# The last edge stage's leftover list filled in two parts, and the table stage one tile deeper

### What is the reference?

```python
edge_index = jnp.stack([src, dst])
h = jnp.maximum(_layernorm(x, axis=-1), 0.0)
x = x + _L0_gnn_ref(h, src, dst, W_self, b_self, W_neigh, gamma, beta, alpha)
h = jnp.maximum(_layernorm(x, axis=-1), 0.0)
x = x + _L1_gnn_ref(h, edge_attr_4, edge_attr_8, edge_index, W_up0, ..., W_out1)

# L0: deg, agg = segment_sum(1, dst), segment_sum(x[src], dst)
#     h = x @ W_self + b_self + (agg / max(deg, 1)) @ W_neigh
#     layer norm, gamma, beta, leaky relu, + x
# L1: x0, x1 = node_feats @ W_up0, W_up1          (the "up" products, a table in DRAM)
#     w1..w4 = mlp(edge_feats); gather x0, x1 by sender; products with edge_attrs
#     segment_sum by receiver; @ W_out0, W_out1
```

### What does the change do?

`fill_list` gets a first and a last unit. The first stage fills `left_d` for the first min(5, all) flagged units, a count that VectorE writes into `meta_row`; the call between the edge stages starts there. `e_step` multiplies a tile two steps behind its transposition rather than one, with three PSUM banks and three SBUF slots for the transposed tile where there were two. ScalarE's `e_step` loop over register-indexed tiles becomes a straight run of steps with constant addresses, and its `hold` is gone. TensorE's was a straight run already.

```diff
+SOON = 5
...
-        meta_row = sb("meta_row", [1, NG + 4 + 5 * P], I32)
+        meta_row = sb("meta_row", [1, NG + 6 + 5 * P], I32)
...
+        FIRST = LIST + 4 * P
...
-        h2T_t, up_t = carve(rows_in_work.rearrange("p a b -> p (a b)"), [(2, D), (2, D)])
+        h2T_t, up_t = carve(rows_in_work.rearrange("p a b -> p (a b)"), [(3, D), (2, D)])
...
-            def fill_list(n, left, pos_i, number, copied, filled):
-
-                n_units = pool.value_load(meta_row[0:1, UNITS + n:UNITS + n + 1], min_val=0, max_val=NG)
-                with pool.If(n_units > 0):
-                    with pool.Fori(0, n_units) as u:
+            def fill_list(n, left, pos_i, number, copied, filled, first, last):
+
+                done = 0 if first is None else pool.value_load(meta_row[0:1, first:first + 1], min_val=0, max_val=NG)
+                n_units = pool.value_load(meta_row[0:1, last:last + 1], min_val=0, max_val=NG)
+                with pool.If(n_units - done > 0):
+                    with pool.Fori(done, n_units) as u:
...
             load_records(bx, left_b, 0, rec_b, 1, 0)
             pool.sem_inc(bl_turn, 1)
             pool.sem_inc(dl_turn, 1)
+            fill_list(1, left_d, pos_d.bitcast(I32), ids_i, s_four[1], s_scattered[1], None, FIRST + 1)
             pool.wait_ge(bx.rec_in, 16)
             barrier(pool, 1)
...
-            fill_list(1, left_d, kept_pos, kept_ids, s_four[1], s_scattered[1])
+            fill_list(1, left_d, kept_pos, kept_ids, s_four[1], s_scattered[1], FIRST + 1, UNITS + 1)
...
-            def e_step(n, s, r):
-
-                if has(n, 2):
-                    act.wait_ge(e_upc, n - 1)
-                    act.dma_start(table1[bass.ds((n - 2) * P, P), :], up_t[:, s, :]).then_inc(e_out[s], 16)
-                if has(n):
+            def e_step(n):
+
+                if 0 <= n - 3 < NT:
+                    m = n - 3
+                    act.wait_ge(e_upc, m + 1)
+                    act.dma_start(table1[m * P:(m + 1) * P, :], up_t[:, m % 2, :]).then_inc(e_out[m % 2], 16)
+                if n < NT:
                     act.wait_ge(e_T, n + 1)
-                    if has(n, 2):
-                        act.wait_ge(e_up, n - 1)
-                    nc.scalar.activation(h2T_t[:, s, :], psum[:, s, :], ACT.Copy).then_inc(e_Tc, 1)
-                if has(n, 1):
-                    act.wait_ge(e_up, n)
-                    act.wait_ge(c_scale, n * 20)
-                    if has(n, 1, least=3):
-                        act.wait_ge(e_out[1 - s], (r - 1 + s) * 16)
-                    hold(act)
-                    nc.scalar.activation(up_t[:, 1 - s, :], psum[:, 4 - s, :], ACT.Identity,
-                                         scale=scale2[:, bass.ds(n - 1, 1)]).then_inc(e_upc, 1)
-
-            rounds(act, e_step, NT + 2)
+                    if n >= 3:
+                        act.wait_ge(e_up, n - 2)
+                    nc.scalar.activation(h2T_t[:, n % 3, :], psum[:, n % 3, :], ACT.Copy).then_inc(e_Tc, 1)
+                if 0 <= n - 2 < NT:
+                    m = n - 2
+                    act.wait_ge(e_up, m + 1)
+                    act.wait_ge(c_scale, (m + 1) * 20)
+                    if m >= 2:
+                        act.wait_ge(e_out[m % 2], m // 2 * 16)
+                    nc.scalar.activation(up_t[:, m % 2, :], psum[:, 3 + m % 2, :], ACT.Identity,
+                                         scale=scale2[:, m:m + 1]).then_inc(e_upc, 1)
+
+            for n in range(NT + 3):
+                e_step(n)
...
+                    setup.link(nc.vector.tensor_scalar(meta_row[0:1, FIRST + n:FIRST + n + 1], rank[0:1, NG - 1:NG],
+                                                       float(SOON if n else 0), None, ALU.min))
...
-            def e_step(n, s, r):
+            def e_step(n):
...
-                if has(n, 1):
-                    pe.wait_ge(e_Tc, n)
-                    if has(n, 3):
-                        pe.wait_ge(e_upc, n - 2)
+                if n >= 2:
+                    t = n - 2
+                    pe.wait_ge(e_Tc, t + 1)
+                    if t >= 2:
+                        pe.wait_ge(e_upc, t - 1)
```

More of the change, by code:

```diff
@@ L556, in fill_list @@
                 pool.nop()
-            fill_list(0, left_b, pos_b.bitcast(I32), ids_i, s_four[0], s_scattered[0])
+            fill_list(0, left_b, pos_b.bitcast(I32), ids_i, s_four[0], s_scattered[0], None, UNITS)
             def load_records(x_, left, row, rec, n, c):
@@ L1437, in _ @@
             pe.wait_ge(b_kept, NT + 1)
-            def e_step(n, s, r):
-                if has(n):
+            def e_step(n):
+                if n < NT:
                     pe.wait_ge(c_h2, n + 1)
-                    if has(n, 2):
-                        pe.wait_ge(e_Tc, n - 1)
+                    if n >= 3:
+                        pe.wait_ge(e_Tc, n - 2)
                     h = big[:, n * D:(n + 1) * D]
-                    nc.tensor.transpose(psum[:, s, 0:P], h[:, 0:MUL], ident[:, :])
+                    nc.tensor.transpose(psum[:, n % 3, 0:P], h[:, 0:MUL], ident[:, :])
                     for m in range(3):
-                        last = nc.tensor.transpose(psum[:, s, (m + 1) * P:(m + 2) * P], h[:, MUL + m::3], ident[:, :])
+                        last = nc.tensor.transpose(psum[:, n % 3, (m + 1) * P:(m + 2) * P], h[:, MUL + m::3], ident[:, :])
                     last.then_inc(e_T, 1)
-                if has(n, 1):
-                    pe.wait_ge(e_Tc, n)
-                    if has(n, 3):
-                        pe.wait_ge(e_upc, n - 2)
+                if n >= 2:
[3 more added lines that the diff above has]
+                        pe.wait_ge(e_upc, t - 1)
                     for m in range(4):
-                        last = nc.tensor.matmul(psum[:, 4 - s, m * MUL:(m + 1) * MUL],
-                                                h2T_t[:, 1 - s, m * P:(m + 1) * P], w_up[:, min(m, 1), :],
+                        last = nc.tensor.matmul(psum[:, 3 + t % 2, m * MUL:(m + 1) * MUL],
+                                                h2T_t[:, t % 3, m * P:(m + 1) * P], w_up[:, min(m, 1), :],
                                                 start=True, stop=True)
                     last.then_inc(e_up, 1)
-            for n in range(NT + 1):
-                e_step(n, n % 2, n // 2)
+            for n in range(NT + 2):
+                e_step(n)
             barrier(pe, 2)
```

### What does the profiler show before the change?

One profiled execution on the slowest core, in us unless ns is written; L12 is line 12 of the kernel. 1 busy time (PEld: TensorE's weight loads), 2 busy tenths in 40 slices (PEclk: granted clock), 3 DMA queues, 4 the chain that ended last, 5 costly groups with the idle time before them and its releaser, 6 DMA issues.

```text
span 2748.9 us, 63565 instructions
## 1 busy us (share of the span) xinstructions
PE 2535.2 (92%) x17687; PEld 1359.4 (49%) x17687; DVE 1825.4 (66%) x4147; ACT 1214.1 (44%) x3246; POOL 1831.8 (67%) x1874
## 2 busy tenths in 40 slices
PE   6998999898998889888976999999999999999998
PEld 3443444444444444444465555555555555555554
DVE  5762001133344556777870999999999999999996
ACT  3444666666666666666654222222222222222222
POOL 1013777777777777777734777777777777777773
PEclk9998999999989998999998999999999999999999
DMA  8776889888999999999963777778887887878785
GB/s 272 238 239 206 246 236 243 243 252 255 257 263 264 271 269 270 280 283 286 295 201 131 216 210 213 211 214 212 212 214 211 213 211 213 212 212 213 211 213 116
DMA packets 334921, 634.04 MB, mean 231 GB/s; under 512 B 100756, under 2 KB 155653, under 8 KB 334760
## 3 DMA queue, kind: packets, MB, share of 16 engines
q0 software_dynamic: 156816, 467.31, 62.5%
q1 hardware_dynamic: 111432, 124.17, 14.9%
q10 hardware_dynamic: 66640, 42.18, 5.0%
HBM read 487.39 MB, written 146.08 MB: 230 GB/s over the span
## 4 chain that ended last, share of the span: by engine, by line
PE 67%; DMA 8%; issue 8%; POOL 7%; ACT 3%; DVE 2%; ACTq 2%; POOLq 1%; SPq 0%; DVEq 0%
PE psum L1536 14%; PE psum L1557 9%; PE psum L1510 7%; PE psum L1569 7%; PE psum L1547 7%; PE psum L1407 6%; PE psum L1393 5%; PE psum L1364 4%; PE psum L1334 3%; PE psum L1381 3%; POOL rows_alone L620 3%; DMA rows_alone<-table,src_idx 3%; POOL work L620 3%; DMA work<-in_x 1%; DMA work<-table,src_idx 1%
## 5 line engine op out<-in xcount | busy, mean ns | idle before, releaser
L620 POOL DMA_INDIRECT work<-table,src_idx x784 | 786.6, 1003 | 283.6 <-issue 223.4
L620 POOL DMA_INDIRECT rows_alone<-table,src_idx x784 | 777.1, 991 | 290.4 <-issue 217.5
L1536 PE MATMUL psum<-late,big 64*128 64x512 f32 x1568 | 392.5, 618 | 0.1
L1407 PE MATMUL psum<-net 128*128 128x256 f32 (+1 forms) x1176 | 372.4, 439 | 1.7 <-ACT net L798 1.0
L1251 DVE TENSOR_TENSOR big<-psum,rows_alone 128x768 f32<-128x768 f32 x392 | 370.8, 946 | 0.0
L1251 DVE TENSOR_TENSOR big<-psum,work 128x768 f32<-128x768 f32 x392 | 370.6, 945 | 0.0
L1186 DVE TENSOR_SCALAR deg<-late 128x1 f32<-128x1 f32 x49 | 7.5, 154 | 532.0 <-DMA late<-acc 528.6
L1557 PE MATMUL psum<-big 128*32 128x256 f32 x4704 | 289.7, 379 | 0.0
L1407 PEld LDWEIGHTS psum<-net 128*128 128x128 f32 (+1 forms) x1176 | 201.8, 198 | 123.6 <-issue 106.4
L914 ACT ACTIVATE big<-psum 128x128 f32<-128x128 f32 x98 | 27.2, 278 | 503.7 <-PE psum L1510 449.6
L1557 PEld LDWEIGHTS psum<-big 128*32 128x32 f32 x4704 | 152.9, 110 | 184.6 <-issue 117.3
(11 more groups left out here) (217 smaller groups left out, 3500.4 us busy)
## 6 DMA issues: line engine op xcount, KB each, us to landing
acc<-work POOLq DMA_DIRECT2D x98, 256.5 KB
hidden<-net ACTq DMA_DIRECT2D x98, 256.0 KB
big<-hidden SPq DMA_DIRECT2D x196, 128.0 KB
out<-big POOLq DMA_DIRECT2D x98, 256.0 KB
acc<-late SPq DMA_DIRECT2D x50, 256.5 KB, 4.3
out<-late SPq DMA_DIRECT2D x50, 256.0 KB, 6.8
late<-acc SPq DMA_DIRECT2D x49, 256.5 KB
work<-in_x SPq DMA_DIRECT2D x49, 256.0 KB, 3.0
```

Source lines behind the costliest of these rows:

```text
L620: nc.gpsimd.indirect_dma_start(rows[s][:, j * D:(j + 1) * D], None, table, bass.IndirectOffsetOnAxis(ap=src_idx[s][:, j:j + 1], axis=0)).t ...
L1407: nc.tensor.matmul(psum[:, 5 + n, 0:HALF], w, h, start=True, stop=True).then_inc(net_layer[n], 1)
L1536: nc.tensor.matmul(psum[:, 2 * i2 + a, :], h3_in[part, s, i2 * P:(i2 + 1) * P], w4_sb[part, :], start=True, stop=True).then_inc(x_.weights, 1)
```

### What were the times without the change?

| what | before |
|---|---|
| median of three runs, us | 2751.2 |
| the profiled execution's own time, us | 2750.4 |
| its span, us | 2748.9 |
| TensorE, VectorE, ScalarE, GpSimd busy, share of the span | 92%, 66%, 44%, 67% |
| last row add of the first edge stage landed, us from the start | 1392.8 |
| indirect DMAs of `fill_list` into `left_d`, four for each flagged unit | 36 |
| first of them issued, last one landed, us from the start | 1402.2, 1486.2 |
| from one L876 copy to the next in ScalarE's loop, us | 1.86 |
| last instruction of the first stage on TensorE; first work after the barrier, us | 239.3; 244.7 |
| last table1 store issued by ScalarE, first work after the second barrier, us | 1493.0; 1502.1 |
| granted TensorE clock, mean, share of 2.4 GHz | 0.955 |

### Faster or slower?

The edit saved 0.52% of the run time.

| | before | changed |
|---|---|---|
| median of six runs, us | 2747.13 | 2733.67 |
| lowest to highest, us | 2743.49 to 2752.38 | 2727.47 to 2736.96 |
| profiled execution's span, us | 2748.9 | 2731.9 |
| granted TensorE clock, mean | 0.955 | 0.956 |

The ratio is 0.9948 with a 95% interval of 0.9932 to 0.9964: 14.3 us less (9.9 to 18.7 of 2747.1).

The account below looks back on a forecast made before the run. The prediction took GpSimd's drain, with ScalarE's and TensorE's chain nearly as long, to bound the second barrier. GpSimd off the path 5.2 plus table stage 6 made 11 us: 2751.2 - 11 = 2740 us, between 2731 and 2749.

Parts of the forecast that it names:

- Two chains of nearly one length: Second barrier: GpSimd's drain ends at 1502.1 us, TensorE's at 1496.9; taking work off GpSimd alone brings little more than its drain.
- Five units cost nothing in the first stage: First stage: five units at 10.8 us take 54 us, GpSimd busy until 227, inside a stage ending at 244.7.
- the 18 us that would have made the kernel slower: First stage: units take 18 us each, first barrier held to 265 us, 20 us late, 2760 us; slower by over 0.3%: 0.04.
- GpSimd was to be done 43 us sooner: Between the edge stages: with five units moved, GpSimd is done some 43 us sooner, drain included, and leaves the path.
- GpSimd off the path is worth 5.2 us: Second barrier: it opens with table1's stage, at 1496.9 us at the latest, a gain of 5.2 us.
- The table stage gives 6 us: Table stage: without ScalarE's register work some 44 looped tiles give back up to 0.21 us each, 9 us, counted as 6.
- the third that was struck off: Table stage: two slots stay for stores and a copy waited 1.07 us for one, so two thirds of 9 us count.
- The deeper pipeline brings little: Table stage: the added depth itself brings little, since ScalarE and not TensorE sets the 1.86 us of a tile.

### Why was the prediction right, and where its sizes were off?

**Main cause of the measured outcome.** Two chains of nearly one length ended at the second barrier: GpSimd's list, records and drain at 1502.1 us, and ScalarE's table stage at 1495.1. The change shortened both, and neither alone was worth what the two are. With the list in two parts alone the kernel took 8.5 us less (3.6 to 13.7), with the table stage changed alone 1.9 us less (interval from 5.2 less to 1.1 more), with both 14.3 us less (9.9 to 18.7). The intervals of the first and the third overlap; what parts them is that with the list in two parts and ScalarE's loop kept the runs took 2736.9 to 2742.0 us, and with ScalarE's steps straight, still one step deep, 2729.5 to 2734.6. The prediction had the two chains as its frame and said 11 us less, 2740 us; measured were 2733.7 us. Of the 6.3 us between, 4.1 are its starting value, 2751.2 us from three runs where six gave 2747.1; the other 2.2 are its terms, both too small.

**Five units cost nothing in the first stage: right.** It had 10.8 us a unit from the one unit seen there, and an end at 227 us in a stage that ends at 244.7. They came 10.7 us apart, not the 18 us that would have made the kernel slower; GpSimd's drain began at 224.0 us and was over at 227.7, 18.6 us before the barrier opened. The six profiled executions put SyncE's drain, the last at that barrier, at 245.4 to 246.4 us with the units and 244.7 to 244.9 without. But from GpSimd's `left_b` copy, which precedes the units, to that drain it was 94.6 to 95.4 us with them and 94.6 and 95.0 without, so at most 0.8 us can be theirs. What moved the earlier part wasn't found. Between the edge stages GpSimd was to be done 43 us sooner; it was 42.0 (1460.1 against 1502.1 us).

**GpSimd off the path is worth 5.2 us: mis-sized.** The prediction let TensorE's drain record, begun at 1490.7 us and 6.2 us long, hold the barrier to 1496.9, and so took 5.2 off the 1502.1 us. With the list in two parts alone the barrier opened at 1490.2 us, 2.1 us before the end of TensorE's record, and with ScalarE's drain. In the changed kernel VectorE was at work behind the barrier at 1486.67 us, while TensorE's record runs to 1481.9 + 6.2 = 1488.1. In the kernel before, ScalarE was through with its drain at 1495.3 us, so the term is 1502.1 - 1495.3 = 6.8 us. Its sign and cause stand.

**The table stage gives 6 us: mis-sized, 10.4 measured** (105.9 to 95.5 us from first copy to drain). The prediction took ScalarE's shorter idle time, 0.21 us a tile, for 9 us and struck a third off for the two store slots that stay. The saving on each tile was as forecast: 1.86 us became 1.64, 9.7 us over the 44 looped tiles. The loop's price is visible as instructions of ScalarE's queue in the kernel before; the rows give count, least/median/most ns, and first and last start:

```profile
L871 ACTq DMA_DIRECT2D table<-work x49: 337/338/390, 1392.4 to 1493.0; - x49
L871 ACTq FUSED_REGOPS  x44: 51/58/65, 1401.0 to 1489.4; - x44
L871 ACTq MOVE table<-work x44: 29/29/29, 1401.1 to 1489.5; - x44
...
L883 ACTq FUSED_REGOPS  x44: 37/37/37, 1401.9 to 1490.2; - x44
```

These three add 0.12 us a tile, on the engine that sets the tile's time; the remaining 0.1 is not itemised (the hold, that is the semaphore increment ahead of the scaled copy, the register waits, the loop's branch and a store issue of 338 ns, against 326, are in it together). What failed is the third that was struck off. Idle time before the scaled copy, by what ended it, in the changed kernel (us in total, times; L1464 is the product matmul):

```profile
  DMA table<-work: 11.6, 8
  PE psum L1464: 0.8, 3
  DVE spread L1184: 0.3, 1
```

Before, the same copy waited 7.6 us for stores, 2.7 for TensorE and 2.8 for VectorE. So by these sums the waits for stores grew by 4.0 us and the others fell by 4.4: 9.7 - 4.0 + 4.4 = 10.1 of the 10.4 us. Part of both is only a wait that changed its name. Early in the stage the kernel before stood still for VectorE, and the changed kernel, at much the same time, for a store; the row of before stands first:

```profile
1400.25 0.69 ACT L883 ACTIVATE work<-psum,scale 128x512 f32<-128x512 f32 x1 [2.25 <-DVE root L1174]
...
1399.08 0.69 ACT L888 ACTIVATE work<-psum,scale 128x512 f32<-128x512 f32 x1 [2.38 <-DMA table<-work]
```

Without these two the waits for stores grew by 1.6 us (7.6 to 9.2 us), where 3 us had been struck off, and the others fell by 2.1 us (3.2 to 1.1), which the sum did not have. Most stores land fast: of 49 stores the median took 2.0 us from issue to landing, the slowest 8.4, and nearly half of the 11.6 us is one wait of 5.0 us, which ends at 1442.8 us as a load of 1.6 MB of edge attributes lands; the kernel before waited 4.4 us at the same place. The Trainium skill, "DMA: Bandwidth & Descriptors", section "Anatomy of one DMA — SWDGE (gpsimd) path", splits the time of a transfer that GpSimd issues into a fixed part of about 2.0 us and a part of bytes / 436e9 seconds. By that a transfer of 256 KB is estimated at 2.6 us. These stores are issued by ScalarE, and the median of 2.0 us for 256 KB agrees with the fixed part alone.

**The deeper pipeline brings little: right.** With the depth taken back and everything else kept the kernel took 2733.95 us (ratio 0.9935, interval 0.9919 to 0.9952), not to be told from the changed kernel's 0.9948. With the depth kept and ScalarE's loop put back it took 2740.4 us (0.9972). In the traces the depth is worth 1.6 to 2.3 us. In the straight run it goes where TensorE, after 4.9 us without work, needed 2.08 and 1.91 us for a product rather than some 1.1 (granted clock 0.73 in the mean over 1443 to 1449 us): without the depth ScalarE waited 0.5 and 0.8 us for it, and with the depth not at all after the like wait. In the loop it was the same: 0.6 and 0.5 us of waiting without the depth, none with it.

**What is left open.** The traces of before and after differ by 17.0 us (the two terms are 6.8 + 10.4 = 17.2), the timed runs by 14.3; the interval holds both. The first edge stage, which no kernel here touches, lasted 1138.2 to 1144.8 us from SyncE's drain to the first copy over the six profiled executions, so one pair of traces can't size this change to better than some 6 us.

### What carries over to other kernels?

Where two chains end at one barrier within a few microseconds, size a change to one by the other's arrival, and look for what shortens both; here 8.5 and 1.9 us apart became 14.3 together, in medians whose intervals are 3 to 5 us to either side. Work that hangs on nothing but early data, such as a list made from the inputs, belongs into the idle time of its engine in an earlier stage. In a stage of some fifty short steps on the engine that sets the time, a loop over register addresses, with a semaphore increment in each step, cost 0.22 us of every 1.86; try the straight run before adding buffers.

### What did the runs show of the hardware?

- GpSimd's drain is long and repeats within 2 ns: at the second barrier 6431 ns in both kernels that filled nine units ahead of it, 7168 ns in all four that filled four there; at the first barrier 2112 and 2114 ns without the five units, and 3747 ns with them. So it changes with the units filled, but more units made it longer at one barrier and shorter at the other. What it waits for wasn't found. It cost nothing where GpSimd wasn't the last to arrive: in the changed kernel it was over at 1460.1 us, 26.5 us before the barrier opened.
- TensorE's drain record at the second barrier is 6.19 us long in all six kernels, and in the changed kernel it ends 1.4 us after VectorE has resumed behind the barrier. For TensorE the start of the drain is the safer thing to read.
- After 5.2 us without work, TensorE's eight product matmuls took 2.05 us instead of 1.13 in the changed kernel; the granted clock over 1443 to 1449 us was 0.64 of 2.4 GHz, a mix of its two levels (1.2 and 2.4 GHz), and 1.00 over 1449 to 1475 us. ScalarE did not wait for these products there. In the same kernel with the depth taken back the like stall cost it 0.5 and 0.8 us at the tiles behind.
